# Embedding gathers paced by TensorE's banks, and a later start of the accumulating DMAs, in a two-layer compressed interaction network

## The edit

- The 32 later gathers are no longer issued in one row. In tiles 0 to 3 GpSimd issues one gather after each of the first six banks that TensorE has finished for ScalarE, and two after the seventh: 8 in each tile, 32 in four tiles. The very first waits for the end of layer 1 of group 0.
- `BY_DVE` goes from 2 to 4: VectorE folds tiles 2 and 3 alone too, so the accumulating DMAs serve tiles 4 to 13 (and half of tile 14). The gathers written into the loop of the accumulating DMAs find none left to do.
- The three loads that broadcast the bias b2 into `scaled` are issued behind the first two loads of W2 and not ahead of them; ScalarE no longer waits for them before the first maps, VectorE waits for them in its first late fold, and GpSimd before its first accumulating DMA.
- The selection matrix is loaded as bytes (0 or 1) and not as float32, so 1/4 of the bytes; ScalarE's copy still makes it float32.

```diff
--- before.py
+++ after.py
@@ -19,6 +19,7 @@
 F32 = mybir.dt.float32
 F32R = mybir.dt.float32r
 I32 = mybir.dt.int32
+U8 = mybir.dt.uint8
 U32 = mybir.dt.uint32
 ALU = mybir.AluOpType
 ACT = mybir.ActivationFunctionType
@@ -32,6 +33,7 @@
 RING = 5
 WARM_UP = (19, 6)
 BUFFERS = 3
+FOLD_GATHERS = 3
 DVE_BANKS = (2, 5, 8)
 W2_LOADS = ((0, 4), (4, 8), (8, 10))
 
@@ -78,7 +80,7 @@
     assert NQ == 2 * RING and S == P and BANK % used[0] == 0
 
 
-    BY_DVE, BY_DMA = 2, NT - 2
+    BY_DVE, BY_DMA = 4, NT - 2
     FIRST_GATHERS = sum(gathers[:2])
 
     def fold_steps(t):
@@ -106,7 +108,7 @@
         circle = [nc.dram_tensor(f"circle{g}", [2 * M, width[g]], F32, kind="Internal").ap() for g in range(NGR)]
 
         idx_parts = sb("idx_parts", [JM, 2, sum(gathers)], I32)
-        sel_raw = sb("sel_raw", [JM, CH + 1, JM])
+        sel_raw = sb("sel_raw", [JM, CH + 1, JM], U8)
         sel = sb("sel", [JM, CH + 1, JM], F32R)
         small = sb("small", [P, J + 1 + per_tile + P])
         row_mask, b1_col = small[0:JM, 0:J], small[:, J:J + 1]
@@ -261,12 +263,12 @@
             sp.dma_start(sel_raw[:, :, :], a["sel"]).then_inc(sel_in, 16)
             sp.dma_start(small[:, :], a["small"]).then_inc(mask_in, 16)
             sp.dma_start(w1_parts[:, :, :, :], a["w1"]).then_inc(w1_in, 16)
-            for n in range(BUFFERS):
-                sp.dma_start(scaled[:, n, AB, :], a["b2"].to_broadcast([P, S])).then_inc(small_in, 16)
 
             sp.wait_ge(gathered[0], 16 * gathers[0])
             for n in range(2):
                 w2_load(n)
+            for n in range(BUFFERS):
+                sp.dma_start(scaled[:, n, AB, :], a["b2"].to_broadcast([P, S])).then_inc(small_in, 16)
             for g in range(1, NGR):
                 n = gathers[g] * D
                 sp.wait_ge(gathered[g], 16 * gathers[g])
@@ -318,17 +320,30 @@
                                accum_op=ALU.add).then_inc(done, 16)
 
             gather(0, FIRST_GATHERS)
-            pool.wait_ge(paired, NP)
-            gather(FIRST_GATHERS, sum(gathers))
+            done = FIRST_GATHERS
+            for t in range(4):
+                for n in range(NA):
+                    wanted = 2 if n == NA - 1 else 1
+                    if t == 0 and n == 0:
+                        pool.wait_ge(l1_done, 1)
+                    else:
+                        pool.wait_ge(y_for_act, NA * t + n)
+                    gather(done, done + wanted)
+                    done += wanted
+            pool.wait_ge(small_in, SMALL)
             for t in range(BY_DVE, BY_DMA):
                 n = t - BY_DVE
                 pool.wait_ge(act_scaled, NA * (t + 1))
                 add_in_flight(t, 12, 20, 8, added_once)
+                wanted = min(FOLD_GATHERS, sum(gathers) - done)
+                gather(done, done + wanted)
+                done += wanted
                 pool.wait_ge(dve_read, NV * (t + 1))
                 pool.wait_ge(added_once, 16 * (n + 1))
                 if n:
                     pool.wait_ge(added_twice, 16 * n)
                 add_in_flight(t, 4, 12, 8, added_twice)
+            assert done == sum(gathers)
             pool.wait_ge(act_scaled, NA * (BY_DMA + 1))
             add_in_flight(BY_DMA, 12, 20, 8, added_once)
 
@@ -506,7 +521,6 @@
             for q in range(4):
                 w2_to_high(q)
             act.wait_ge(mask_in, 16)
-            act.wait_ge(small_in, SMALL)
             first_maps(0)
             for q in range(4, 6):
                 w2_to_high(q)
@@ -569,6 +583,8 @@
 
                 dve.wait_ge(fold_step, fold_steps(t) + 1)
                 dve.wait_ge(act_scaled, NA * (t + 1))
+                if t == 0:
+                    dve.wait_ge(small_in, SMALL)
                 add_blocks(t, 12, 20, 8).then_inc(fold_step, 1)
 
             def fold_end(t):
@@ -704,7 +720,7 @@
     m = (h + k) % M
 
     wanted = np.concatenate([part_h[None, :], m.T], axis=0)
-    sel = (part_h[:, None, None] == wanted[None, :, :]).astype(np.float32)
+    sel = (part_h[:, None, None] == wanted[None, :, :]).astype(np.uint8)
     small = np.zeros((P, J + 1 + per_tile + P), np.float32)
     small[0:J * M, 0:J] = part_k[:, None] == np.arange(J)[None, :]
     small[:, J] = np.asarray(inputs["L0_rec_b1"])
```

## The program it belongs to

```python
def _cin_layer(x0, xk, W, b):
    out = jnp.einsum('bhd,bmd,shm->bsd', xk, x0, W) + b[None, :, None]
    return jax.nn.relu(out)
def _L0_rec_ref(x0, W1, b1, W2, b2):
    x1 = _cin_layer(x0, x0, W1, b1)          # (1024, 128, 16)
    x2 = _cin_layer(x0, x1, W2, b2)
    return jnp.concatenate([x1.sum(axis=-1), x2.sum(axis=-1)], axis=-1)
...
e = jnp.stack([tbl_0[ids[:, 0]], ..., tbl_38[ids[:, 38]]], axis=1)   # (1024, 39, 16)
z = _L0_rec_ref(e, L0_rec_W1, L0_rec_b1, L0_rec_W2, L0_rec_b2)
h = jnp.concatenate([z, dense_ctx], axis=1)                          # (1024, 272)
h = jnp.maximum(h @ W_top1 + b_top1, 0.0)
h = jnp.maximum(h @ W_top2 + b_top2, 0.0)
y = h @ W_top3                                                       # (1024, 1)
```

## Baseline

| What | Value |
|---|---|
| time, median of 3 runs (lowest to highest) | 225.09 us (224.81 to 229.93) |
| the profiled execution, its own time | 223.94 us |
| span of its slowest core, core 1 | 221.7 us |
| spans of the 8 cores | 200.4 to 221.7 us |
| core 1: TensorE, VectorE, ScalarE, GpSimd busy | 176.6, 127.6, 132.2, 71.2 us |
| core 1: `scaled<-scaled` in the chain that ended last | DMA 19% of the span |
| core 1: pieces "another core or an unknown queue" in that chain | 4.70 us from 58.87, 9.76 us from 64.74 |
| core 1: the first load of `sel_raw` in that chain | 6.37 us from 1.23 |
| core 1: wait of ScalarE for DMA `scaled<-scaled`, through VectorE's fold | 5.0 us between 84 and 145 |
| core 3: longest wait of ScalarE at its scaling line | 15.0 us ("issue") |

### Its profile

The page is one execution under the profiler, slowest core; times in us unless marked ns, Lnnn a source line. Parts: engine busy times, 40 slices in busy tenths (PEclk is TensorE's granted clock), DMA queues, the critical chain, the costliest instruction groups (busy, mean ns, idle before and its releaser), DMA issues.

```text
span 221.7 us, 2512 instructions; the slowest of 8 cores (200.4 to 221.7 us)
## 1 busy us (share of the span) xinstructions
PE 176.6 (80%) x709; PEld 134.1 (60%) x709; DVE 127.6 (58%) x335; ACT 132.2 (60%) x462; POOL 71.2 (32%) x74
## 2 busy tenths in 40 slices
PE   0485975994720199999999896599899998999996
PEld 0365852772410177687777674477677776887655
DVE  0022847514000696965885951964988849788961
ACT  2100379240220557699878982569988799999402
POOL 4782488788785000111203110311311112113000
PEclk9996799597665559999999999799999999999999
DMA  4626886289616800479496998469558556587200
GB/s 85 184 30 170 226 140 123 30 145 192 148 7 101 175 2 0 95 123 224 116 191 117 152 200 160 77 117 188 96 99 157 113 109 117 113 154 151 38 0 0
DMA packets 13957, 25.83 MB, mean 117 GB/s; under 512 B 2820, under 2 KB 9854, under 8 KB 13688
## 3 DMA queue, kind: packets, MB, share of 16 engines
q0 software_dynamic: 5008, 13.45, 34.2%
q1 hardware_dynamic: 8936, 12.24, 25.6%
HBM read 11.99 MB, written 0.57 MB: 57 GB/s over the span
## 4 chain that ended last, share of the span: by engine, by line
PE 52%; DMA 21%; DVE 7%; issue 7%; another core or an unknown queue 7%; ACT 5%; POOL 1%; SPq 0%; POOLq 0%; ACTq 0%
DMA scaled<-scaled 19%; PE y_bank L399 11%; PE y_bank L401 10%; PE y_bank L400 10%; PE x_bank L375 8%; PE y_bank L352 4%; DVE scaled L552 4%; ACT scaled L485 3%; DMA sel_raw<-in_sel 3%; DVE scaled L544 2%; PE y_bank L363 2%; PE y_bank L410 2%; DVE x_low L613 1%; PE y_bank L466 1%
## 5 line engine op out<-in xcount | busy, mean ns | idle before, releaser
L485 ACT ACTIVATE scaled<-y_bank,x 128x128 f32<-128x128 f32 x432 | 118.8, 402 | 53.2 <-PE y_bank L401 28.1
L399 PE MATMUL y_bank<-w_high,x_low 128*128 128x512 f32 (+1 forms) x160 | 78.3, 490 | 24.0 <-DVE x_low L613 12.3
L544 DVE SCALAR_TENSOR_TENSOR scaled<-y_bank,x,scaled 128x128 f32<-128x128 f32 x192 | 53.9, 343 | 53.7 <-remote 26.1
L400 PE MATMUL y_bank<-w_low,x_high 128*128 128x512 f32 (+1 forms) x160 | 64.8, 405 | 0.0
L401 PE MATMUL y_bank<-w_high,x_high 128*128 128x512 f32 (+1 forms) x160 | 64.7, 404 | 0.0
L317 POOL DMA_DIRECT2D scaled<-scaled x25 | 21.8, 912 | 109.3 <-DMA scaled<-scaled 49.5
L308 POOL DMA_INDIRECT emb<-in_table,idx x44 | 49.0, 1113 | 18.7 <-issue 11.3
L399 PEld LDWEIGHTS y_bank<-w_high,x_low 128*128 128x128 f32 x160 | 31.9, 199 | 38.1 <-DVE x_low L613 13.2
L552 DVE TENSOR_TENSOR scaled<-scaled 128x768 f32<-128x768 f32 (+4 forms) x72 | 40.1, 556 | 9.6 <-DMA scaled<-scaled 7.8
L375 PE MATMUL x_bank<-pairs,w_parts 117*128 117x384 f32 (+3 forms) x84 | 33.1, 489 | 6.5 <-issue 6.5
L400 PEld LDWEIGHTS y_bank<-w_low,x_high 128*128 128x128 f32 x160 | 32.1, 200 | 8.8 <-issue 0.3
(11 more groups left out here) (53 smaller groups left out, 66.6 us busy)
## 6 DMA issues: line engine op xcount, KB each, us to landing
scaled<-scaled POOLq DMA_DIRECT2D x25, 512.0 KB, 4.7
pairs<-circle SPq DMA_DIRECT2D x8, 409.5 KB
w_raw<-in_w SPq DMA_DIRECT2D x2, 1024.0 KB, 8.3
pairs<-circle SPq DMA_DIRECT2D x4, 351.0 KB
wt<-in_W_top SPq DMA_DIRECT2D x2, 512.0 KB
w_parts<-in_w SPq DMA_DIRECT2D x1, 819.0 KB
emb<-in_table,idx POOLq DMA_INDIRECT x44
near<-circle SPq DMA_DIRECT2D x12, 58.5 KB
```

The costliest lines, as they stand in the source:

```text
L399: pe.matmul(dst, low, w2_high[:, cols], start=True, stop=False)
L400: pe.matmul(dst, high, w2_low[:, cols], start=False, stop=False)
L485: ins = act.activation(scaled[:, t % BUFFERS, MB * n + k, :], y_bank[:, q % RING, k * S:(k + 1) * S], ACT.Copy, scale=x0[:, g % 2, u * M + ...
L544: ins = dve.scalar_tensor_tensor(out=mine, in0=y_bank[:, q % RING, n * S:(n + 1) * S], scalar=x0[:, g % 2, u * M + m:u * M + m + 1], in1=mine,
```

## On the chip

The kernel now needs 10.8% less time.

The changed kernel took 207.11 us (median of four runs, 201.38 to 218.13), the kernel before 226.62 us (224.81 to 229.93). The ratio is 0.892, with a 95% interval of 0.879 to 0.905, so the change makes the kernel about 11% faster. (Two of the four times, 211.77 and 218.13 us, fell in runs in which the chip granted two cores a clock of about 0.83; the ratio rests on the runs without that, here 202.45 and 201.38 us, and the span of such a core tells nothing of a standstill.) The execution shown here took 202.45 us.

The account below looks back on a forecast made before the run. The prediction took the slowest core, stalled while 32 gathers run in one row, to set the time. It summed 225.1 - 14.5 (stalls) + 3 (folding) - 1 (start) = 212.6 us, predicting 213 us, range 204 to 224 us.

Parts of the forecast that it names:

- The main cause: While 32 gathers run in one row, the slowest core's engines stall; gathers tied to finished banks would stop such stalls lasting.
- the size of the standstill: In core 1's chain, two pieces with unknown releaser, 4.70 and 9.76 us, were to go: 14.5 us saved.
- the start: At the warm-up, the smaller selection matrix and moved loads were to give perhaps 1 us; first gathers still end the wait.
- The term for the folding: VectorE folding tiles 2 and 3 alone adds 5.2 us, partly hidden, with fewer accumulating-DMA waits; charged 3 us.
- The suspected mechanism: Something the stalled engines need, perhaps their next instructions, stands behind the stream of gathers; no separate size, not proven by trace.
- The way to the other side: Stalls stay, VectorE adds 5.2 us in folding, late gathers hold up following groups: 231 us; slower by over 2%, chance 0.14.

## Review

### Why the prediction had the direction and half the size

The prediction had the kernel at 213 us, 5.4% under 225.1; measured were 207.11 us and a ratio of 0.892, so 10.8%.

**The main cause, and the step that was right.** The time before was that of two cores that stood still in tile 1, and the change ends that by holding the gathers back when TensorE falls behind. With only the pacing undone, all else as changed, the kernel took 220.86 us (207.11 with the pacing, and 202.45 in its profiled execution), with a wait of 22.4 us on core 3 and spans of 208 to 226 us on cores 0 to 3. With 8 gathers paced in tile 0 and the other 24 in one row from tile 1 on, one core still stood still in two of the three runs that can tell (217.4 us); with the row of the kernel before cut from 32 gathers to 16 it took 213.7 instead of 227.7 us. In the four traces with a standstill, ten cores had one, and on each VectorE, or ScalarE where only it was held up at the end, came back 1.9 to 5.2 us after GpSimd had issued the last gather of the row. The prediction read this rule off one row (VectorE's return at 73.82 us, last gather at 69.61), and it held each time.

**The step that failed: the size of the standstill.** The prediction took away 14.5 us, the two pieces of the chain whose releaser the profile did not know (4.70 and 9.76 us). Tile 1 of that core took 33.0 us, and 10.4 us after the change: the standstill was worth 22.6 us. The rest of it stood in the chain under other names, as waits for a bank of TensorE, as issue, and as matrix products at a lower clock: the granted clock of that core was 0.65 of full speed over tile 1 and 0.50, the lower level of 1.2 GHz, from 64.7 to 76.4 us, after TensorE had worked for only 1.02 of the 5.9 us ahead of that. A wait of VectorE of 19.27 us stood in the rows that the prediction quoted, and would have been the better measure. Comparing a tile of the slow core with the same tile of an undisturbed one (33.0 against 10.4 us on core 4) gives it. From the slowest core before to the slowest after the kernel gained 21.4 us in the profiled executions where the sum had 12.5: 8.1 us more from the standstill and 5.6 us more from the later tiles, which were charged 3 us and gained 2.6, less 4.8 us for the start, which was to give 1 us and cost 3.8.

**The term for the folding had the wrong sign.** The prediction charged 3 us for VectorE's folding of tiles 2 and 3. With the accumulating DMAs put back to tile 2 and the gathers still paced the kernel took 213.3 us (213.96 in its profiled execution, 202.45 with the change whole): the fold's 2.65, 0.95 and 1.22 us hide beside ScalarE and TensorE but for 0.8 us a tile, while the DMAs for these tiles made a later tile 13 to 18 us long. On the core that set the time before, nothing of this was to be seen (8.5 us in tile 4): it stood still until its gathers were through. Cores 4 to 7 of the same trace, which did not stand still, had 13.3 to 19.2 us in tile 4.

**The start was not worth 1 us.** The first scaling began 6.1 us earlier and tile 0 took 9.9 us longer, 3.8 us lost on the slowest core. The bias loads had been in the way of the first gathers and now stand among the second group's. With them put back the time was the same, 206.5 us (202.01 in its profiled execution), since a later tile then waited for its pairs.

**The suspected mechanism is not what the traces show.** The prediction guessed at instructions that wait behind the gathers. The readers stopped only between banks, and what came late was TensorE's word that a bank is done: products that ended at 55.97 us by the profile, their reader's start at 73.82, and the signal's own record at 73.73. With at most four gathers on their way, and no tie to TensorE, no core stood still in tiles 1 to 3 (210.1 us) and no bank but the first of a tile was begun over 3 us late. That the unpaced row causes the delay is shown; that it does so by the gathers under way is likely. Whether their number or their rate counts, where on the way the signal or the product waits, and why only cores 0 to 3 are hit, stays open.

**The way to the other side** (standstill stays, fold adds, 231 us) did not come about; with one row and the rest of the change the time was 220.9 us, so even then VectorE's fold would not have made the kernel slower.

### What to carry to other kernels

When cores with the same program differ by 10% in span, compare them stage by stage: the stage that differs, not the named waits of the chain, has the size of the loss. A long row of small indirect DMAs from GpSimd is worth holding back by something, the banks of the consumer or a limit on what is under way, even where the row needs nearly all of GpSimd's time anyway; of the two the banks gave the shorter time here. The accumulating DMAs were not free in the stages full of gathers and loads: there the engine's own add, though busier, was shorter.

### What the runs showed of the hardware

- TensorE's completions reached VectorE and ScalarE up to 19.7 us after the computed end before the change (core 3, products ended at 50.56 us, ScalarE's start at 70.24) and up to 21.4 us with the pacing alone undone (core 3, 44.35 and 65.73), while TensorE went on 0.06 us after ScalarE had freed its bank. It happened on cores 0 to 3 alone in the traces, and all six runs of the changed kernel with one row have the long spans there (208 to 226 us, and 192 to 201 us on cores 4 to 7).
- Three broadcast loads of 64 KB that read one row of 512 bytes held up the gathers beside them by some 4 us, where their 192 KB would take 1.7 us at the 117 GB/s that the core moved on average (an estimate): on core 3 SyncE saw the first six gathers landed at 12.61 us without them and at 16.90 us with them. Two of the eight cores, 4 and 5, were spared (13.06 and 13.43 us with them).
- A gather took GpSimd 1.00 to 1.22 us while VectorE stood still and up to 3.13 us while it subtracted, multiplied or folded. The Trainium skill, "SBUF — State Buffer", section "Who interferes with whom", says that a VectorE instruction with two inputs in SBUF gets in the way of a GpSimd instruction that reads SBUF, and that TensorE and ScalarE never wait on the ports. The trace agrees on the first (a gather of 3.01 us at 65.04, beside VectorE's multiplication and fold). On the second, TensorE's banks came late and ScalarE stood too, so by that page the standstill is not this contention; no run here tried it apart.
